# First layer in pairs of batches, two dense stages a block ahead, x split by GpSimd during the sort

### Which function is being tuned?

```python
def _L0_gnn_ref(x, edge_row, edge_col, edge_val, W1, W2):
    def spmm(edge_row, edge_col, edge_val, m):
        gathered = edge_val[:, None] * m[edge_col]
        return jax.ops.segment_sum(gathered, edge_row, num_segments=12500)
    h = jax.nn.relu(spmm(edge_row, edge_col, edge_val, x @ W1))
    return spmm(edge_row, edge_col, edge_val, h @ W2)
# layer 2 (_L2_gnn_ref): h = logmap0(x) @ W + b; weighted segment_sum; relu; expmap0; relu
x = _layernorm(x + _L0_gnn_ref(x, src, dst, edge_weight, W1, W2))
x = _layernorm(x + _L1_gnn_ref(...))
x = _layernorm(x + _L2_gnn_ref(...))
x = _layernorm(x + _L3_gnn_ref(...))
```

### What was edited?

- `GC` goes from 27 to 28 chunks a group, so there are 56 groups and 392 batches a pass.
- `split_rows` is dropped. In the sort's block GpSimd takes x in 49 pieces of 256 rows (four operations each, one piece per group), with SyncE loading and storing.
- `cell_pass` has four sets of buffers (rows, selections, blocks, fetched rows) and takes batches in pairs: TensorE gathers two batches, then scatters the two before them; the indirect DMAs of a pair wait for that pair's gathers.
- `gcn_dense` computes the first product of block b+1 before the second product of block b, with two hidden buffers.
- `project("hyp")` stages and transposes two blocks ahead, and VectorE takes the projected rows of block b+1 out between two steps of block b's split.

```diff
-GC = 27
+GC = 28
-JQ = 2
-JP = SJ - JQ
+JQ = (2, 2)
+JP = (SJ - JQ[0], SJ - JQ[1])
...
# edge_tables, GpSimd in the sort
+                    def piece(j, v, loaded):
+                        x = piece_x[v]
+                        pool.wait_ge(sem(f"xin{v}"), loaded)
+                        pool.wait_ge(sem("kept0"), j * 16 + 16)
+                        pool.sem_inc(sem("issued"), 1)
+                        c(nc.gpsimd.tensor_copy(piece_parts[:, 0, :, :], x))
+                        c(nc.gpsimd.tensor_tensor(x, x, piece_parts[:, 0, :, :], ALU.subtract))
+                        pool.sem_inc(sem("issued"), 1)
+                        c(nc.gpsimd.tensor_copy(piece_parts[:, 1, :, :], x))
+                        nc.gpsimd.tensor_tensor(piece_parts[:, 2, :, :], x, piece_parts[:, 1, :, :],
+                                                ALU.subtract).then_inc(sem("parts"), 1)
...
                     pack(0, 0)
-                    with pool.Fori(0, GB // 2) as it:
+                    with pool.Fori(0, PIECES // 2) as it:
+                        c.loop(it, 6)
+                        for v in range(2):
+                            piece(it * 2 + v, v, it * 16 + 16)
+                            pack(it * 2 + (v + 1), 1 - v)
+                        c.end()
...
-        def split_rows(table):
...
# cell_pass, GpSimd
-                            for v in range(2):
-                                pool.wait_ge(sem("staged"), sg * GB + it * 2 + (v + 1))
+                            for u in range(4):
+                                if u % 2 == 0:
+                                    pool.wait_ge(sem("gat"), sg * GB + it * 4 + (u + 6))
+                                    pool.sem_inc(sem("issued"), 1)
+                                pool.wait_ge(sem("staged"), sg * GB + it * 4 + (u + 1))
...
# cell_pass, VectorE
-                                to_slots(n + 1, 1 - v, sg * (GB * 8) + it * 16 + (16 + 16 * v))
-                                to_sources(n, v)
+                                for v in range(2):
+                                    to_slots(n + (v + 2), (u + v + 2) % 4,
+                                             sg * (IT * 16) + it * 16 + (16 + 16 * (u >= 2)))
+                                for v in range(2):
+                                    to_sources(n + v, u + v)
...
# cell_pass, TensorE
+                    def four(sg, it, at, begin):
+                        loaded = sg * (IT * 16) + it * 16 + (at * 4 + 16)
+                        for u in range(0, 4, 2):
+                            n = sg * GB + it * 4 + (at + u)
+                            for v in range(2):
+                                gather(n + (v + 2), (u + v + 2) % 4, loaded + 16 * (u == 2))
+                            if begin and u == 0:
+                                pe.wait_ge(sem("sent"), sg + 1)
+                                clear(True)
+                            for v in range(2):
+                                q = 16 * JQ[v]
+                                scatter(n + v, u + v, sg * (IT * q) + it * q + (at // 4 * q + q))
...
-                                gather(n + 1, 1 - v, sg * (GB * 8) + it * 16 + (16 + 16 * v))
-                                scatter(n, v, sg * (GB // 2 * 16 * JQ) + it * (16 * JQ) + 16 * JQ)
...
# gcn_dense, TensorE
+                    def one(it, u, more):
+                        b = it * 2 + u
+                        if more:
+                            first_product(b + 1)
                         pe.wait_ge(sem("h1r"), b + 2)
...
-                                                        stage[:, h, t * P:(t + 1) * P], W2s[:, h, :],
+                                                        hid[u][:, h, t * P:(t + 1) * P], W2s[:, h, :],
...
# project("hyp"), VectorE
                             nc.vector.tensor_tensor(tiles(xblk[:, u, :]), tiles(tout[:, u, 0:BW]),
                                                     split_parts[u][:, 0, :, :], ALU.subtract
                                                     ).then_inc(sem("rest"), 1)
+                            if more:
+                                rows_out(it + u, 1 - u)
+                            if not isinstance(it, int):
+                                xT_block(b + 2, u)
                             low_part(b, u)
```

More of the change, by code:

```diff
@@ L44 @@
 AW = SG * SJ
-GC = 27
+GC = 28
 HS = P // 2
-JQ = 2
-JP = SJ - JQ
+JQ = (2, 2)
+JP = (SJ - JQ[0], SJ - JQ[1])
+QA = (0, JQ[0])
+QP = JQ[0] + JQ[1]
 GB = -(-(-(-E // P)) // GC)
-assert GB % 2 == 0 and (GB + 1) * GC <= EC and AW * SW <= NPAD and AW <= P
+assert GB % 4 == 0 and (GB + 1) * GC <= EC and AW * SW <= NPAD and AW <= P
 CELLS = SG * GB * SJ
-CT = -(-(CELLS + SJ) // P)
+CT = -(-(CELLS + 2 * SJ) // P)
 BC = SJ * P
-PC = JP * P
+PC = (JP[0] * P, JP[1] * P)
 TOP = TILES * P - SW
@@ L614, in gnn_kernel, with edge_tables @@
         iota256 = tout_flat[:, 2 * RELS * D - SW:2 * RELS * D]
-        FETCH = (SG * GB + 1) * JQ
+        FETCH = (SG * GB // 2 + 1) * QP
         fetch = state[:, NPAD - FETCH:NPAD]
         spread = tout_flat[0:GC, 0:GC * P // 2].bitcast(BF16).rearrange("p (c e) -> p c e", e=P)
-        def edge_tables():
+        PT = 2
+        PIECES = TILES // PT
+        piece_x = [sq[:, v * PT * D:(v + 1) * PT * D].rearrange("p (t f) -> p t f", f=D) for v in range(2)]
+        piece_parts = sq[:, 2 * PT * D:2 * PT * D + 3 * PT * D // 2].bitcast(BF16).rearrange(
+            "p (t i f) -> p i t f", i=3, f=D)
+        def edge_tables(table):
             with nc.Block() as block:
@@ L637, in _ @@
                     c(nc.vector.tensor_copy(gbase_i[:, 0:GB], gbase[0:1, :]))
-                    c(nc.vector.memset(gbase_i[:, GB:GB + 1], 0))
+                    c(nc.vector.memset(gbase_i[:, GB:GB + 2], 0))
                     runs = whole[:, 0:GB * GC].rearrange("p (b c) -> p b c", c=GC)
@@ L748, in _ @@
                     pool.sem_inc(sem("resid"), 1)
                     pack(0, 0)
-                    with pool.Fori(0, GB // 2) as it:
+                    with pool.Fori(0, PIECES // 2) as it:
[4 more added lines that the diff above has]
+                        c.end()
+                    c.off, c.n = PIECES // 2 * 6, 0
+                    piece(PIECES - 1, 0, PIECES // 2 * 16 + 16)
@@ L751, in _, with load, keep @@
+                    with pool.Fori(PIECES // 2, GB // 2) as it:
                         for v in range(2):
                             pack(it * 2 + (v + 1), 1 - v)
+                @block.sync
+                def _(sp):
+                    def load(j, v):
+                        sp.wait_ge(sem("parts"), j + 1)
+                        sp.dma_start(piece_x[v], table[bass.ds(j * (PT * P), PT * P), :].rearrange(
+                            "(t p) f -> p t f", p=P)).then_inc(sem(f"xin{v}"), 16)
+                    def keep(j):
+                        sp.wait_ge(sem("parts"), j + 3)
+                        sp.dma_start(xparts[bass.ds(j * (PT * P), PT * P), :].rearrange(
+                            "(t p) c -> p t c", p=P), piece_parts.rearrange("p i t f -> p t i f")
+                        ).then_inc(sem("kept0"), 16)
+                    sp.sem_inc(sem("kept0"), 16)
+                    sp.sem_inc(sem("parts"), 2)
+                    load(0, 0)
+                    load(1, 1)
+                    with sp.Fori(0, PIECES // 2 - 1) as it:
+                        for v in range(2):
+                            keep(it * 2 + v)
+                            load(it * 2 + (v + 2), v)
+                    keep(PIECES - 3)
+                    load(PIECES - 1, 0)
+                    keep(PIECES - 2)
+                    keep(PIECES - 1)
+                    sp.wait_ge(sem("kept0"), PIECES * 16 + 16)
+                    sp.wait_ge(sem("xin0"), (PIECES + 1) // 2 * 16)
+                    sp.wait_ge(sem("xin1"), PIECES // 2 * 16)
@@ L885, in _ @@
                     dve.wait_ge(sem("tbuilt"), -(-(CT + FT) // 4))
-                    indirect = cells(node[:, 0:CELLS])[:, :, :, JP:SJ]
+                    indirect = cells(node[:, 0:CELLS])[:, :, :, min(JP):SJ]
                     c(nc.vector.tensor_tensor(
                         indirect, indirect,
[L889 to L893, removed]
+                        gbase.unsqueeze(1).unsqueeze(3).to_broadcast([P, SG, GB, SJ - min(JP)]), ALU.add))
+                    pairs = node[:, 0:CELLS].rearrange("p (q v j) -> p q v j", v=2, j=SJ)
+                    lists = fetch[:, 0:SG * GB // 2 * QP].rearrange("p (q i) -> p q i", i=QP)
+                    for v in range(2):
+                        c(nc.vector.tensor_scalar(lists[:, :, QA[v]:QA[v] + JQ[v]], pairs[:, :, v, JP[v]:SJ],
+                                                  float(N - 1), None, ALU.min))
+                    c(nc.vector.memset(fetch[:, SG * GB // 2 * QP:FETCH], 0.0))
                 @block.tensor
@@ L927, in _ @@
                     sp.wait_ge(sem("stored0"), 48)
-            fence()
-        part = [xT[:, 0, :], xT[:, 1, :]]
```

(119 more changed lines are left out.)

76 lines of the change are left out of this document (38 added, 38 removed).

### Where does the old version spend its time?

One profiled execution on the slowest core, in us unless ns is written; L12 is line 12 of the kernel. 1 busy time (PEld: TensorE's weight loads), 2 busy tenths in 40 slices (PEclk: granted clock), 3 DMA queues, 4 the chain that ended last, 5 costly groups with the idle time before them and its releaser, 6 DMA issues. The chain is left out here.

```text
span 10776.9 us, 275696 instructions
## 1 busy us (share of the span) xinstructions
PE 7528.6 (70%) x88315; PEld 6740.6 (63%) x88351; DVE 6269.2 (58%) x21527; ACT 2636.6 (24%) x7285; POOL 6069.2 (56%) x5927
## 2 busy tenths in 40 slices
PE   5994999997999997633333343899982566666665
PEld 4884989895898895333333333788881455555553
DVE  7995666664666666311111126677766566666666
ACT  3552222222222223200000002111111333333333
POOL 1332555552555552377777760677760777777773
PEclk7887999998999998855555566999996666666665
DMA  1005555553555555411111123333332111111113
GB/s 40 0 0 131 133 131 132 132 133 110 131 132 133 130 133 148 168 52 52 52 52 52 52 56 97 109 110 109 110 99 73 47 49 49 49 49 49 50 49 69
DMA packets 826148, 930.48 MB, mean 86 GB/s; under 512 B 135365, under 2 KB 720557, under 8 KB 825709
## 3 DMA queue, kind: packets, MB, share of 16 engines
q1 hardware_dynamic: 640390, 537.10, 17.2%
q0 software_dynamic: 185216, 386.21, 15.9%
q10 hardware_dynamic: 487, 6.55, 0.2%
HBM read 801.28 MB, written 134.46 MB: 87 GB/s over the span
## 5 line engine op out<-in xcount | busy, mean ns | idle before, releaser
L475 POOL DMA_INDIRECT ring<-att_table,idx x1592 | 1766.2, 1109 | 501.3 <-issue 455.0
L475 POOL DMA_INDIRECT ring<-rel_table,idx x1568 | 1486.5, 948 | 486.9 <-issue 477.2
L542 PE MATMUL psum<-sel,ring 128*128 128x128 f32 x3136 | 725.3, 425 | 1267.5 <-DMA ring<-rel_table,idx 1267.5
L1168 PE MATMUL psum<-state,ring 128*128 128x128 bf16 x24420 | 1511.8, 220 | 41.6 <-DVE ring L1115 34.1
L1122 DVE TENSOR_SCALAR state<-iota_row,state 128x128 f32<-128x128 f32 x5684 | 1530.1, 348 | 0.0
L542 PEld LDWEIGHTS psum<-sel,ring 128*128 128x128 f32 x3136 | 677.8, 328 | 1315.6 <-issue 1315.6
L1168 PEld LDWEIGHTS psum<-state,ring 128*128 128x128 bf16 x24420 | 1374.1, 98 | 152.2 <-issue 52.1
L1101 POOL DMA_INDIRECT ring<-gcn_table,idx x812 | 781.1, 962 | 747.9 <-ACT idx L1146 624.1
L1101 POOL DMA_INDIRECT ring<-rows,idx x812 | 781.2, 962 | 736.8 <-ACT idx L1146 612.9
L1346 POOL DMA_INDIRECT state<-hyp_table,state x980 | 962.7, 982 | 337.1 <-issue 281.3
L1182 PE MATMUL psum<-state 64*128 64x128 f32 x16240 | 1125.7, 282 | 0.3 <-DVE state L1122 0.2
(11 more groups left out here) (407 smaller groups left out, 13467.7 us busy)
## 6 DMA issues: line engine op xcount, KB each, us to landing
state<-xparts SPq DMA_DIRECT2D x814, 192.0 KB
state<-drow SPq DMA_DIRECT2D x814, 160.0 KB
rel_table<-tout SPq DMA_DIRECT2D x98, 512.0 KB, 2.6
ring<-xparts SPq DMA_DIRECT2D x199, 192.0 KB
ring<-srow SPq DMA_DIRECT2D x199, 192.0 KB
ring<-rows SPq DMA_DIRECT2D x70, 448.0 KB
ring<-att_table,idx POOLq DMA_INDIRECT x1592
ring<-rel_table,idx POOLq DMA_INDIRECT x1568
```

The lines of the kernel that those rows point to most:

```text
L475: pool.indirect_dma_start(out=ring[:, u, k, 0:width], out_offset=None, in_=table, in_offset=bass.IndirectOffsetOnAxis(ap=idx[:, u, k:k + 1 ...
L542: last = nc.tensor.matmul(psum[:, u % 2, 0:WIN], ring[:, u, k, 0:D], sel[:, u % 2, k, :], start=(k == 0), stop=(k == K - 1))
L1168: last = nc.tensor.matmul(rowsP[v][:, j * P:(j + 1) * P], reach[v][:, t, j * P:(j + 1) * P], xwin[v][:, t, i, :], start=(t + i == 0), stop ...
```

### What were the times without the change?

| quantity | value |
|---|---|
| median of 3 runs | 10769.82 us (10767.44 to 10773.94) |
| profiled execution, its own time | 10778.69 us |
| span of its trace | 10776.9 us |
| mean granted TensorE clock | 0.793 |
| busy: TensorE, weight loads, VectorE, ScalarE, GpSimd | 70%, 63%, 58%, 24%, 56% |

### Faster or slower?

Change in run time: -3.6%.

The changed kernel takes 10376.58 us (median of 4 runs, 10370.35 to 10385.47) against 10768.63 us for the kernel before on the same chip: a ratio of 0.9636, 95% interval 0.9619 to 0.9653, or 392 us less.

The account below looks back on a forecast made before the run. The prediction took TensorE to bound the two cell passes; 104 + 20 + 79 - 10 + 4 (fewer groups' fixed costs) + 23 + 35 = 255 us off 10,770 gave 10,515 us, range 10,420 to 10,590.

Parts of the forecast that it names:

- 28 batches fewer: Two cell passes: 392 batches a pass instead of 406, at about 3.7 us a batch, saves 104 us.
- TensorE's order: Cell passes: TensorE's work in a batch is unchanged, so pairing wins only its idle 1.5 to 4%.
- the waits at the window ends stay: Cell passes: the waits at the seven window ends were expected to remain despite pairing.
- the 20 us that the forecast took for idle time: Cell passes: pairing was to recover 20 us of some 80 us of TensorE's idle time.
- The forecast's way to a slower kernel: Cell passes: fetches starting after a pair's gathers cost TensorE 1.5 us in each of 392 pairs, 11,100 us; slower 0.04.
- Dropping the stage of its own that split x: Before the first cell pass: the separate stage, 843.1 to 922.5 us, goes away, saving 79 us.
- The delay that GpSimd's pieces bring to the sort: Sort: GpSimd's new work falls into its waiting time; 10 us charged for delays.
- The forecast's 2 us for a piece's four operations: Sort: four 128x256 GpSimd operations take about 2 us of a group's 4.8 us wait.
- The first layer's dense stage: Layer one's dense stage: computing a block ahead hides 23 of TensorE's 25.4 us wait for the ReLU.
- The stretch with the hyperbolic projection: Hyperbolic projection: 35 us taken from VectorE's waits of 18.0 and 25.2 us for TensorE.

### Why was the prediction right in direction and short in size?

The forecast was 10,515 us, 255 us less than before, in a range of 10,420 to 10,590; 10376.58 us were measured, 392 us less. Faster was right. The main cause of the measured outcome is the two cell passes of layer one: by the traces they went from 3032.0 to 2762.8 us, 269 us less, where the forecast had 124 (104 for fewer batches, 20 for the pairs). The largest part of it, 134 us, is TensorE's new order of two gathers, then two scatters. It splits into these steps:

- **28 batches fewer** (14 a pass): 88 us, measured with 28 chunks a group as the only change. The forecast said 28 x 3.7 = 104 us. Right, a little too large: the waits grew by 11 us in that kernel.
- **TensorE's order**: 134 us, and this is the step that failed. The forecast held that "TensorE's work in a batch is unchanged, so pairing can win only its idle 1.5 to 4%". The count of matmuls is unchanged, but not the time they take: with pairs two batches take 6.78 us, and with the order alone put back 7.08, with 60 + 56 instructions in both and granted clock 1.00. In the two passes that is 134 us (2877.0 against 2742.9, in kernels that differ in the order alone), 120 of them in the batches and the rest in longer waits where one of the seven windows of a pass ends. Two batches had four borders between gathers on 128 rows and scatters on 64 rows and have two now; at a border the first weight load starts with its matmul instead of 0.11 us ahead. The two borders saved are 0.30 us, 0.15 us a batch. That the rows matter is shown by scatters made to take 128 rows: there alternating costs 18 us over both passes, not 134. The slower scatters of that test could hide a part of the cost. The Trainium skill, "TensorEngine Tiling (Array Packing)", section "Key Properties", says that changing the tiling mode drains TensorE. The runs agree with this as far as they go, with 0.30 us for the way there and back; the drain itself is in no trace. The busy share hid the cost: in 100 us at the same clock TensorE is 100.00% busy with 1640 instructions in the alternating order and 100.00% busy with 1716 in pairs.
- **Four sets of buffers**: 67 us, the step from the kernel before with 28 chunks a group (2943.7 us in the passes) to the changed kernel with alternating order and without the wait ahead of the fetches (2877.0). More than 25 us from a window's end, 137 batches took over 0.2 us longer than the median, 71 us in all; none do in the second kernel, while the waits nearer to the ends stay (87 us and 93). So that the waits at the window ends stay was right, but the 20 us that the forecast took for idle time was too little. This figure is the difference of two runs that differ in more than the buffers, not a single edit; that the buffers did it is not shown.
- **The later start of the fetches** costs 20 us: without that wait the kernel took 10354.98 us. The forecast's way to a slower kernel, 1.5 us lost in each of 392 pairs, has the wrong size: only 6 pairs away from the window ends took over 0.2 us longer than the median, 5 us in all, and the rest of the 20 us lies near those ends.

The other terms. Dropping the stage of its own that split x was put at 79 us, and 76 came: with the stage put back and GpSimd's pieces taken out, the start of the first cell pass came 40.9 us later although the sort got 35 us shorter. The delay that GpSimd's pieces bring to the sort was put at 10 us and was 35. The forecast's 2 us for a piece's four operations was right for GpSimd alone: the first piece, with VectorE idle, took 2.1 us. What it left out is the other engine: over all 49 pieces the mean is 3.95 us, and the subtraction of 0.67 us took 1.90 beside a 128x1372 operation of VectorE. So GpSimd's next product runs later and meets VectorE's cast, 510 instead of 182 ns in the mean; by the lines of the two kernels, the cast and two 128x1372 operations of VectorE took 32 us longer. The Trainium skill, "SBUF — State Buffer", section "Who interferes with whom", says that a VectorE cast can take, in its two-port modes, the pair of ports that VectorE shares with GpSimd, and that whichever engine issues first has the pair for the whole instruction. The timeline agrees: the cast begins while GpSimd's product runs and ends with it (414.58 and 414.55 us). In which mode the cast ran, no trace shows.

```profile
412.08 2.47 POOL L750 TENSOR_TENSOR acc<-acc,ring 128x1372 bf16<-128x1372 bf16 x1
...
413.55 1.03 DVE L726 CAST sel<-sel 128x28 int32<-128x28 f32 x1
```

The first layer's dense stage gave 25 us (forecast 23), and there the traced wait was the right price: TensorE's 25.4 us for the ReLU are gone. The stretch with the hyperbolic projection gave 34 us (forecast 35), and that is partly luck. The forecast took 35 of the 43.2 us that VectorE waited for TensorE; those waits fell by only 6.8 us, and VectorE's waits for ScalarE, which the forecast did not count, fell by 24.

Not foreseen: attention and the last norm are 33 us shorter and layer 3's sum with its neighbours 9 us longer. With 28 chunks a group as the only change these were already 23 us shorter and 14 us longer, so most goes with the group size and not with the pairs, as far as one trace of each can say. The attention's 1592 gathers show it as 1088 ns each instead of 1109, with the same median of 944. The kernel with 28 chunks alone has 1094. Why a group size of layer one reaches into attention stays open.

### What carries over to other kernels?

Count the instructions an engine gets through in a window, not only its busy share: here a TensorE that was 100% busy still won 4% of a batch when matmuls on 128 rows and on 64 rows were put into longer runs of one kind. Price each border by comparing the start-to-start time of two equal groups across it and without it. Work moved into another engine's idle time is priced by the instructions it will meet there, on both engines: a piece on GpSimd grew from 2.1 to 3.95 us, and VectorE paid 32 us for the 49 pieces.

### What did the runs show of the hardware?

- Behind gathers, fp32 matmul instructions on 128 rows follow each other at about 114 ns (20 in 2.29 us), those on 64 rows at about 61 (20 in 1.22 us), and at 56 behind another scatter (20 in 1.12 us): making the scatters take all rows cost 1139 us over both passes. The 64-row ones use the two halves of the rows in turn; whether one alone is that short or two overlap, these runs do not show.
- Going from 128-row bf16 to 64-row fp32 matmuls and back costs TensorE 0.30 us (7.08 - 6.78); with 128 rows throughout, going from bf16 to fp32 and back costs 0.05 us (9.71 - 9.66).
- A GpSimd subtraction of 128x256 fp32 elements took 0.67 us while VectorE was idle and 1.90 us beside a 128x1372 operation of VectorE; VectorE's 128x28 cast took 0.18 us alone and 1.03 us when it began during a 2.47 us product of GpSimd.
